# A graph layer on one core: three VectorE instructions of a dense chunk in two halves each

### What is the reference?

```python
# layer 0: degree-weighted neighbour sum
deg  = ones(N).at[src].add(1.0);  dinv = rsqrt(deg)
y    = segment_sum((dinv[src] * dinv[dst])[:, None] * x[src], dst) + (dinv * dinv)[:, None] * x
x    = layernorm(x + y)
# layer 1: messages along the edges, then a dense combine at every node
h    = gelu(concat([x[src], x[dst], edge_attr]) @ W_m1 + b_m1)
box  = segment_sum(gelu(h @ W_m2 + b_m2), dst)
c    = gelu(concat([x, box]) @ W_c1 + b_c1)
x    = layernorm(x + x + gelu(c @ W_c2 + b_c2))
```

### What was edited?

Each of three long VectorE instructions of a dense chunk (the residual add into `zT`, the subtraction of the mean from `x_in`, the multiply of `x_in` by the reciprocal root) becomes two instructions over 512 elements each; the semaphore is raised by the second. What is computed and the waits before it stay.

```diff
                 if b.real():
                     s = b.two
                     dve.wait_ge(d_og, b.n + 1)
-                    dve.scalar_tensor_tensor(zT[:, s, :], xT[:, s, :], 2.0, zT[:, s, :], ALU.mult, ALU.add
-                                             ).then_inc(d_zT, 1)
+                    for i in range(2):
+                        part = slice(i * 512, (i + 1) * 512)
+                        ins = dve.scalar_tensor_tensor(zT[:, s, part], xT[:, s, part], 2.0, zT[:, s, part], ALU.mult, ALU.add)
+                    ins.then_inc(d_zT, 1)
                 root_step(2)
                 if c.real():
                     dve.wait_ge(d_m, c.n + 1)
-                    dve.scalar_tensor_tensor(x3, wide(dsum[:, 0, :], J, D), -1.0 / D, x3, ALU.mult, ALU.add
-                                             ).then_inc(d_xc, 1)
+                    for i in range(2):
+                        part = slice(i * J // 2, (i + 1) * J // 2)
+                        ins = dve.scalar_tensor_tensor(x3[:, part, :], wide(dsum[:, 0, part], J // 2, D), -1.0 / D,
+                                                       x3[:, part, :], ALU.mult, ALU.add)
+                    ins.then_inc(d_xc, 1)
...
                     xa = col3(x_in[:, a.slot, :])
-                    dve.scalar_tensor_tensor(xa, wide(rstd[:, 0:J], J, D), 1.0, xa, ALU.mult, ALU.mult).then_inc(d_x1, 1)
+                    for i in range(2):
+                        part = slice(i * J // 2, (i + 1) * J // 2)
+                        ins = dve.scalar_tensor_tensor(xa[:, part, :], wide(rstd[:, part], J // 2, D), 1.0, xa[:, part, :],
+                                                       ALU.mult, ALU.mult)
+                    ins.then_inc(d_x1, 1)
```

### What did one profiled run look like?

How to read it: one execution, slowest core, us unless ns; L and a number is a source line. 1 busy time by engine, 2 the same in 40 slices (tenths; PEclk the granted TensorE clock), 3 DMA queues, 4 the chain that set the end, 5 groups by cost and what they waited for, 6 DMA issues and landing times. The chain is left out here.

```text
span 1620.8 us, 23487 instructions
## 1 busy us (share of the span) xinstructions
PE 1008.6 (62%) x5753; PEld 600.2 (37%) x5753; DVE 1141.8 (70%) x3597; ACT 698.0 (43%) x1572; POOL 1209.5 (75%) x1188
## 2 busy tenths in 40 slices
PE   1992777777777775576666662004999999920000
PEld 0220344444444443466566662002555555510000
DVE  2998899999999996699999996002777777720000
ACT  1792666666666664033333333002666666610000
POOL 0787777777777777777777777777777777777775
PEclk9995899999999998778888896556999999965555
DMA  5102455555555652111111220012333333100000
GB/s 152 24 20 47 141 181 179 188 196 192 179 179 187 191 177 90 51 41 41 41 41 52 59 62 29 23 40 58 84 75 82 78 78 79 55 23 23 22 19 8
DMA packets 111479, 141.25 MB, mean 87 GB/s; under 512 B 60676, under 2 KB 71721, under 8 KB 111305
## 3 DMA queue, kind: packets, MB, share of 16 engines
q10 hardware_dynamic: 27527, 80.42, 14.5%
q0 software_dynamic: 37632, 29.82, 8.2%
q1 hardware_dynamic: 46230, 30.00, 7.3%
HBM read 77.90 MB, written 68.11 MB: 90 GB/s over the span
## 5 line engine op out<-in xcount | busy, mean ns | idle before, releaser
L1234 POOL DMA_INDIRECT x_all<-in_x_dram,idx x392 | 432.1, 1102 | 160.8 <-issue 119.2
L1254 POOL DMA_INDIRECT x1t<-x_all,idx x196 | 196.4, 1002 | 59.7 <-issue 59.1
L1279 POOL DMA_INDIRECT out_dram<-x_all,idx x196 | 195.7, 998 | 59.7 <-issue 58.8
L1244 POOL DMA_INDIRECT d_all<-dinv_t,idx x196 | 192.8, 984 | 59.8 <-issue 52.5
L1270 POOL DMA_INDIRECT x_all<-x1t,idx x196 | 190.2, 970 | 61.4 <-issue 53.2
L708 PE MATMUL ps<-xT,sq 128*128 128x196 bf16 x1568 | 185.5, 291 | 51.5 <-DVE xT L1105 47.0
L708 PEld LDWEIGHTS ps<-xT,sq 128*128 128x128 bf16 x1568 | 167.1, 115 | 64.4 <-issue 52.2
L666 PE MATMUL ps<-xT,wx_d 64*96 64x512 f32 x392 | 138.4, 641 | 38.4 <-ACT cT L508 38.4
L1146 DVE TENSOR_TENSOR_SCAN x_in<-x_in,ps 64x512 f32<-64x512 f32 x49 | 62.9, 1284 | 123.3 <-PE ps L753 120.7
L536 ACT ACTIVATE t_e<-vc_e 128x64 f32<-128x64 f32 x196 | 47.7, 244 | 235.4 <-DVE vc_e L1099 235.4
L508 ACT ACTIVATE cT<-ps,bc 96x512 f32<-96x512 f32 x196 | 123.0, 678 | 3.5 <-PE ps L666 3.4
(11 more groups left out here) (154 smaller groups left out, 2335.0 us busy)
## 6 DMA issues: line engine op xcount, KB each, us to landing
x_in<-in_x_dram ACTq DMA_DIRECT2D x48, 512.0 KB, 4.0
x1t<-x_in ACTq DMA_DIRECT2D x48, 512.0 KB, 4.7
out_dram<-outb ACTq DMA_DIRECT2D x48, 512.0 KB, 4.9
x_in<-next_t SPq DMA_DIRECT2D x49, 256.0 KB, 3.4
x_all<-in_x_dram,idx POOLq DMA_INDIRECT x392, 2.7
mask<-prev_t SPq DMA_DIRECT2D x49, 128.0 KB
cT<-look_t SPq DMA_DIRECT2D x49, 128.0 KB
d_all<-dinv_t,idx POOLq DMA_INDIRECT x196
```

The costliest lines, as they stand in the source:

```text
L1234: pool.indirect_dma_start(x_e[:, c, t, h, :], None, x, at(c, h * TPC + t)).then_inc(g_x[c % 4], 16)
L1244: pool.indirect_dma_start(d_all[:, column:column + 1], None, dinv_t, at(c, t)).then_inc(g_d[c % 4], 16)
L1254: pool.indirect_dma_start(x1t, at(c, 2 * TPC + t), x_e[:, c, t, 1, :], None, bounds_check=N - 1, oob_is_err=False).then_inc(q_sc[c % 4], 16)
L1279: pool.indirect_dma_start(out, at(k, 3 * TPC + t), x_e[:, k, t, 0, :], None, bounds_check=N - 1, oob_is_err=False).then_inc(r_sc[n % 4], 16)
```

### How fast was the old version?

| | |
|---|---|
| time, median of 3 runs (lowest to highest) | 1619.78 us (1618.37 to 1621.16) |
| profiled execution: its time, its span | 1622.44 us, 1620.8 us |
| busy in the span: GpSimd, VectorE, TensorE, ScalarE | 1209.5, 1141.8, 1008.6, 698.0 us |
| 400 to 500 us (dense): VectorE, TensorE, GpSimd, ScalarE busy | 98.00, 79.64, 77.74, 67.57 us |
| scatters L1254: busy, idle just before them | 196.4, 59.7 us |
| gathers L1270: busy, idle | 190.2, 61.4 us |
| scatters L1279: busy, idle | 195.7, 59.7 us |
| chain that ended last | GpSimd 17%, issue 9%, DMA 5%; it goes back no further than 1104 us |

### What was predicted before the run?

GpSimd's chain of transfers was taken to bound the kernel. Some 48 chunks at 0.93 us of waiting make 44 us; about 0.5 us per chunk instead saves some 20 us of 1,620.8, giving 1,600 us, range 1,580 to 1,621.

### Faster or slower?

The edit cost 3.3% of the run time.

The changed kernel takes 1673.42 us (median of 6 runs, 1669.39 to 1675.95) against 1620.01 us for the kernel before on the same chip: 1.0326 times as long, 95% interval 1.0308 to 1.0344. That is 53 us slower.

A forecast was written before the change was run, and what follows sets the result against it.

The forecast's parts named there:

- what sets the end: Whole kernel: GpSimd's five groups of indirect transfers set the end, busy plus idle about 1,608 of 1,620.8 us.
- a transfer gets in at the seam of the root multiply: Dense chunk: a transfer early in a long instruction waits about 0.4 instead of 0.9 us, with halves of about 0.65 us.
- the transfers' 1.25 us beat against the halves: Dense chunks: stepping transfers against the halves gave about 0.5 us of waiting per chunk in place of 0.93, some 20 us less.
- the step by which GpSimd gets through between any two instructions: Dense chunk: GpSimd waits only for the long VectorE instruction to end, then gets through before the next; undisturbed transfers take 0.95 us.
- at 631.86: Transfer starting inside the residual add, ending 0.81 us after it although a short VectorE product follows at once.
- the slower beat: VectorE in the dense stage: three more instructions, 0.25 us per chunk, 12 us in all, off the path but shifting the phase.
- The other side: Dense chunks: overlapping halves keep GpSimd out, 350 transfers wait 80 us in place of 44, about 1,656 us; slower given 0.11.

### Why was the prediction wrong?

The forecast was 1,600 us, 20 us less than before; the kernel took 1673.42 us, 53 us more.

**The main cause.** Splitting the root multiply (the multiply of `x_in` by the reciprocal root) lets the GpSimd transfer that waits for it through at its seam, some 0.5 us earlier than before. All later transfers of the chunk then arrive earlier, and one that used to slip past the end of the residual add now meets the add in its middle. That one is not let through until the mean subtraction behind the add is over: 1.91 us of waiting on average, 44 times, where the kernel before had one wait of 0.87 to 0.94 us per chunk. Waiting per chunk is 0.27 + 1.91 us, 2.18 us as summed, in place of 0.93, and GpSimd, whose five groups of transfers make the kernel's length, is 53.4 us longer. With the split of the root multiply alone the kernel took 1675.29 us; with the other two splits alone it took 1619.92 us beside 1620.3 us for the kernel before.

**Right: what sets the end.** The prediction said that GpSimd's chain sets the end and that every microsecond there reaches it. Busy and idle of its five groups went from 1608.6 to 1662.0 us, 53.4 us, and the time by 53 us. VectorE's speed had no part in this: a chunk takes it 9.67 us before and 9.68 us after.

**Right: a transfer gets in at the seam of the root multiply.** The prediction read in the trace that a transfer waits for a long VectorE instruction with two operands in SBUF and gets in when it ends; the transfer is then done 0.82 us later. The split turned that wait from 0.93 to some 0.3 us. The Trainium skill, "SBUF — State Buffer", section "Who interferes with whom", says that VectorE and GpSimd share a port pair, and that a VectorE instruction with two SBUF inputs contends with a GpSimd instruction that reads SBUF. The traces agree: the transfers wait for the add, the mean subtraction and the root multiply, and none is delayed that starts in a row sum (one input; 452.33 in the kernel after, 0.94 us) or in the output multiply, which reads PSUM (451.08, 0.95 us).

**Wrong: the step that failed.** The prediction stepped the transfers' 1.25 us beat against the halves and let each through at the next seam or end, so that transfers which came to touch the add or the mean subtraction would have short waits, 0.5 us per chunk in all. The kernel has 2.18 us. What failed is the step by which GpSimd gets through between any two instructions. It rested on two kinds of places: one at which nothing long with two SBUF inputs follows (the root multiply, behind which comes the multiply that reads PSUM), and one from the end of the stage, at 631.86, where the mean subtraction no longer followed the add. The steady run of seed (the short instruction that starts the reciprocal root), add, short product and mean subtraction is neither. There a transfer that came 0.45 to 0.61 us into the add missed the seam of the add, its end and the next seam. The seam is not even needed: with the add and the mean subtraction whole, the wait was 1.78 to 1.85 us, and with the seam moved from 512 to 384 elements 1.91 us.

**Wrong, with no harm: the slower beat.** The prediction put three more instructions at 0.25 us per chunk. In the changed kernel the beat grew by 0.01 us. With the seed moved ahead of the row sum it grew by 0.21 us, with no harm to the end either: that kernel is the fastest of all.

**The other side was named, with another mechanism.** The prediction gave 1,656 us for halves that leave no gap and transfers spread evenly. What happened is a fixed pattern, one long wait per chunk at the same place, 44 times, and an open seam at the root multiply.

**What closes the run of instructions to GpSimd, and what stays open.** With the seed moved ahead of the 1.2 us row sum of `x_in`, so that the row sum and not the seed stands right ahead of the add, and all three splits kept, the kernel took 1600.46 us: in every other chunk the transfer now met the add 0.22 us after its start and waited 0.33 us, in the others it met the add 0.92 to 0.97 us after its start and waited some 0.2 us. With that order and the transfers delayed, so that one came 0.72 us into the add, it waited 0.43 us, to the end of the add, and the kernel took 1623.03 us. With the order of the changed kernel and transfers delayed to 0.86 us into the add, the wait was still 1.64 us, and the kernel took 1674.57 us. So the place in the add, short of its last 0.2 us, is not what decides. The kind of the short instructions plays no part: with the seed given two operands the kernel took 1672.15 us, with the other short one-operand instruction (the scaled variance) given two as well 1674.65 us. This also ended a first theory, that a seed held by a transfer keeps the port for the add.

What does decide is narrowed down to two things that came together. One is the order. The other is a short idle time of VectorE, which the moved seed brings with it, as it has to wait for the instruction right ahead of it: 0.10 us in the chunk, 1.2 us before the add, where the changed kernel has none in the 3.7 us before the add. The traces speak for the idle time: in the unmoved order, too, all 10 transfers that met an add with an idle time of 0.08 us or more in the 1.3 us before it got in at its seam or end, although the mean subtraction followed at once. One such is in the last dense chunk of the run with the split root multiply alone, with 0.08 us idle ahead of the row sum and a wait of 0.84 us for the whole add. But one transfer each in that run (0.56 us into the add, a wait of 0.54 us) and in the run with both short instructions changed (0.56 us, no wait) got in without such an idle time, against 264 that did not, and a kernel that adds only the idle time was not run. Why VectorE keeps GpSimd out in the one case and not in the other is open. And how much of the 20 us gained by the early seed would come without any split was not tried.

### What carries over to other kernels?

Where GpSimd prepares indirect transfers beside a full VectorE, count the waits of the transfers themselves and where in VectorE's sequence they fall: here the two engines locked into a fixed pattern (7 transfers per chunk before, 6 after, 15 in two chunks with the early seed), and a shorter wait at one place moved the next transfer to another. Before forecasting a gain from shorter instructions, look in the trace for a transfer that really got in at the kind of place that the forecast uses, with the same instructions ahead and behind. Trying another order of the short instructions costs little: with all three splits kept, moving one of them was worth 73 us here (1673.42 to 1600.46 us).

### What did the runs show of the hardware that was not expected?

- A transfer can wait through a whole run of VectorE instructions with two SBUF operands, across two to four of their boundaries: 1.91 us in the changed kernel, 1.78 to 1.85 us with add and mean subtraction whole. Behind an idle time of VectorE of 0.08 us or more, at most 1.3 us before the add, none of the transfers in eleven traces did.
- The reverse wait exists too, for short one-operand instructions: the one that starts the reciprocal root takes 0.38 us in place of 0.21 us and ends with the transfer (452.90 + 0.38 = 453.28, transfer 452.33 + 0.94 = 453.27). With two tensor operands the same step took 0.18 us beside the same transfer. Where this happened, the add behind it started on time. The Trainium skill, "SBUF — State Buffer", section "SBUF: two separate sides", says that of a VectorE instruction with two SBUF inputs and a GpSimd operation that reads SBUF, whichever starts first gets the port pair for the whole instruction and the other fully blocks. The traces differ where the transfer was first, if its record in the profile counts as such an operation: the add at 452.99 began while a transfer had 0.28 us to go, and its two halves took the usual 1.29 us.
- Splitting one 1024-element instruction cost VectorE little: two halves end after 1.29 us, the whole after 1.21 to 1.22 us, and the beat of the chunk went from 9.67 to 9.68 us.
